# Cross-attention with covered waits taken out and a ring of 12 exponential tiles

**Trace summary.** The page is one execution under the profiler, slowest core; times in us unless marked ns, Lnnn a source line. Parts: engine busy times, 40 slices in busy tenths (PEclk is TensorE's granted clock), DMA queues, the critical chain, the costliest instruction groups (busy, mean ns, idle before and its releaser), DMA issues. The chain is left out here.

```text
span 3954.8 us, 61545 instructions
## 1 busy us (share of the span) xinstructions
PE 3238.0 (82%) x17440; PEld 2360.8 (60%) x17440; DVE 2597.3 (66%) x4543; ACT 1834.1 (46%) x4273; POOL 1315.5 (33%) x1166
## 2 busy tenths in 40 slices
PE   3777778786976999999999999999992999991499
PEld 2555666564764666666666666666651788771387
DVE  5666667674664766666666776766665665777853
ACT  2545445453443444444444444444443334766763
POOL 1223223231333555555555555555550110000000
PEclk9899898897997999999999999999995999996799
DMA  1000100001333111111111111111104445778874
GB/s 57 24 15 28 28 28 14 28 24 51 112 120 82 30 40 32 43 44 36 44 41 41 40 34 44 38 32 44 39 12 191 136 157 177 256 276 325 295 258 156
DMA packets 289129, 343.48 MB, mean 87 GB/s; under 512 B 137760, under 2 KB 162336, under 8 KB 287776
## 3 DMA queue, kind: packets, MB, share of 16 engines
q1 hardware_dynamic: 284608, 320.40, 25.7%
q0 software_dynamic: 4320, 20.97, 1.4%
HBM read 228.04 MB, written 113.25 MB: 86 GB/s over the span
## 5 line engine op out<-in xcount | busy, mean ns | idle before, releaser
L1451 DVE TENSOR_REDUCE b_neg_max<-b_max 112x1 fp32r<-112x750 f32 x512 | 480.2, 938 | 425.8 <-PE b_max L1257 422.2
L1537 POOL TENSOR_TENSOR b_summed<-b_summed,b_expo 125x448 f32<-125x448 f32 x512 | 623.3, 1217 | 379.6 <-ACT b_expo L1364 353.1
L1364 ACT ACTIVATE b_expo<-b_score 125x448 f32<-125x448 f32 x768 | 406.0, 543 | 571.1 <-PE b_score L1275 556.7
L1257 PE MATMUL b_max<-b_k_high,b_qs 128*112 128x512 f32 (+1 forms) x1024 | 305.3, 380 | 109.2 <-DVE b_neg_max L1451 109.0
L1286 PE MATMUL b_pv<-b_expo,b_v 125*64 125x224 f32 x3072 | 358.2, 370 | 0.0
L709 POOL TENSOR_TENSOR a_prob<-a_prob,a_inv_total 112x448 f32<-112x448 f32 (+1 forms) x128 | 164.7, 1308 | 479.3 <-DVE a_inv_total L659 479.3
L1257 PEld LDWEIGHTS b_max<-b_k_high,b_qs 128*112 128x112 f32 x1024 | 149.5, 180 | 254.6 <-DVE b_neg_max L1451 153.4
L1274 PE MATMUL b_score<-b_qs,b_k_high 128*125 128x448 f32 x768 | 296.9, 387 | 0.3 <-DVE b_q_max L1458 0.2
L1275 PE MATMUL b_score<-b_q_max,b_k_low 68*125 68x448 f32 x768 | 284.3, 370 | 0.0
L1286 PEld LDWEIGHTS b_pv<-b_expo,b_v 125*64 125x64 f32 x3072 | 201.8, 139 | 117.6 <-issue 57.7
L67 PE MATMUL d_prod<-f_wd_high,f_d_ot_high 128*128 128x512 f32 x336 | 133.1, 396 | 138.5 <-DVE f_d_ot_low L2362 138.4
(11 more groups left out here) (301 smaller groups left out, 8654.0 us busy)
## 6 DMA issues: line engine op xcount, KB each, us to landing
b_q<-qn SPq DMA_DIRECT2D x512, 56.0 KB, 2.0
b_craw<-in_ctx_t_dram SPq DMA_DIRECT2D x96, 250.0 KB, 2.8
gate<-f_g_out SPq DMA_DIRECT2D x84, 256.0 KB, 2.0
f_g_in<-gate SPq DMA_DIRECT2D x42, 512.0 KB, 4.3
up<-f_g_out SPq DMA_DIRECT2D x84, 256.0 KB, 2.3
f_o_u<-up SPq DMA_DIRECT2D x42, 512.0 KB, 9.1
f_d_p<-gated SPq DMA_DIRECT2D x72, 256.0 KB, 4.3
f_d_u<-up SPq DMA_DIRECT2D x72, 256.0 KB, 4.6
```

What stands on the lines that cost most here:

```text
L1257: m = pe.matmul(max_bank[0:TQ, c0:c1], qs[:, h, q * TQ:(q + 1) * TQ], k_high[:, j, c0:c1], start=True, stop=True)
L1364: act.activation(expo[place(u, t)][:, :], score_bank[t % 2][0:CW, 0:2 * SEQ], ACT.Exp).then_inc(exp_done, 1)
L1451: dve.tensor_reduce(neg_max[:, s:s + 1], max_bank[0:TQ, 0:CTX], AX.X, ALU.max, negate=True).then_inc(max_done, 1)
L1537: pool.tensor_tensor(summed[u % 2][:, :], first_[:, :], second[:, :], ALU.add).then_inc(summed_done, 1)
```

**Old kernel.**

| what | value |
|---|---|
| median time | 3953.65 us |
| profiled execution: time, span | 3957.29 us, 3954.8 us |
| granted TensorE clock, mean of the span | 0.931 |
| busy in the span: PE, DVE, ACT, POOL | 82%, 66%, 46%, 33% |
| exponentials (ACT, L1364), 768 of them: busy | 406.0 us, 543 ns each |
| the same: idle just before them | 571.1 us, of which 556.7 us behind the scores (PE, L1275) |

**Computes.**

```python
q = (latent @ wq.T).reshape(B, S_q, H, D)      # H = 16, D = 64
k = (inputs @ wk.T).reshape(B, S_kv, HK, D)    # HK = 4
v = (inputs @ wv.T).reshape(B, S_kv, HK, D)
q = rmsnorm(q, q_norm_w)
k = rmsnorm(k, k_norm_w)
...
scores = jnp.einsum('bkgqd,bksd->bkgqs', q, k)
attn = jax.nn.softmax(scores.astype(jnp.float32), axis=-1).astype(q.dtype)
out = jnp.einsum('bkgqs,bksd->bkgqd', attn, v)
...
return out @ wo.T
```

**Change tried.** The ring of exponential tiles goes from 8 to 12 buffers. On TensorE, the waits for the low parts of queries and keys, for the shift and for the values are made at the first step of a unit or of four units, and the value products wait for exponentials once in three tiles. On ScalarE, the exponentials no longer wait for the ring's readers, the high parts of keys and queries no longer wait for the scores of the batch before, and the high part of the attention result waits for the output products once in four units. Waits for semaphores are instructions of their own in the program; no arithmetic changes and no step moves.

```diff
-        RING = 8
+        RING = 12
...
             def rough_scores(b, u, s):
...
-                pe.wait_ge(qt_low, at(b, 8, u + 1))
-                pe.wait_ge(kt_high, at(b, 6, 3 * (j // 2) + 3))
+                if s == 0:
+                    pe.wait_ge(qt_low, at(b, 8, u + 1))
+                    if u % 4 == 0:
+                        pe.wait_ge(kt_high, at(b, 6, 3 * (j // 2) + 3))
                 wait(pe, max_done, at(b, 32, 4 * u + s))
...
             def scores(b, u, t):
...
-                pe.wait_ge(shift_done, at(b, U, u + 1))
-                pe.wait_ge(kt_low, at(b, 6, 3 * (j // 2) + 3))
+                if t == 0:
+                    pe.wait_ge(shift_done, at(b, U, u + 1))
+                    if u % 4 == 0:
+                        pe.wait_ge(kt_low, at(b, 6, 3 * (j // 2) + 3))
                 wait(pe, exp_done, at(b, 48, 6 * u + t - 1))
...
             def weigh_values(b, u, t):
...
-                pe.wait_ge(exp_done, at(b, 48, 6 * u + t + 1))
-                pe.wait_ge(v_done, at(b, 2, j // 2 + 1))
+                if t % 3 == 0:
+                    pe.wait_ge(exp_done, at(b, 48, 6 * u + t + 3))
+                if t == 0 and u % 4 == 0:
+                    pe.wait_ge(v_done, at(b, 2, j // 2 + 1))
...
             def high_k(b, n):
...
-                if n % 3 == 0:
-                    wait(act, score_done, at(b - 1, 48, 24 * half + 24))
...
             def high_q(b, n):
...
-                wait(act, score_done, at(b - 1, 48, 6 * n + 6))
...
             def exponent(b, u, t):
...
-                if not (isinstance(b, int) and b == 0 and i < RING):
-                    act.wait_ge(ring_used, at(b, 48, i - RING + 1))
-                    act.wait_ge(summed_done, summed_to(b, (i - RING) // CT, (i - RING) % CT))
...
             def high_attn(b, u, _):
...
-                wait(act, wo_done, at(b - 1, 4, 2 * (u // 4) + 2))
+                if u % 4 == 0:
+                    wait(act, wo_done, at(b - 1, 4, 2 * (u // 4) + 2))
```

**Outcome.** The edit cost 1.0% of the run time.

The kernel after takes 3996.86 us (median of 6 runs, 3973.97 to 4005.3); the kernel before, in the runs beside it, 3951.4 us. The ratio is 1.010, 95% interval 1.007 to 1.0131: slower by about 1% (the two medians alone stand 1.0115 to 1). The profiled execution of after is its longest (4005.3 us, span 4003.5 us). The length of the runs goes with the mean granted clock of TensorE: 0.930 in the shortest, 0.921 in the longest.

The account below looks back on a forecast made before the run. TensorE was taken to set the pace in cross-attention, held by VectorE's maxima; hidden waits gave nothing, and 128 x 0.05 = 6 us, part given back to the maxima, led to 3948 us, between 3927 and 3957.

Parts of the forecast that it names:

- The waits on TensorE are hidden behind running products: Cross-attention: some 27 satisfied waits a unit leave TensorE, taken in while earlier products run, so removing them shows nothing there.
- a price of 0.095 us a record: TensorE's value products against sums: 0.76 us difference over 8 records; four records make 0.38 us.
- the 0.15 us left over in both: Cross-attention on TensorE: time beside the record price in value products and sums alike, read as hidden waits.
- About 6 us may be won where TensorE's queue is not ahead: Behind just-released products and transposes: 0.05 us a unit, 128 units, 6 us, part given back to the maxima wait.
- Nearly nothing in this stage waits for ScalarE, and no order of work changes, so its part is worth nothing: Cross-attention: ScalarE waits for TensorE's scores, 556.7 of 571.1 us; every removed wait is implied by an earlier one.
- The rival: TensorE runs ahead into a worse order of maxima, 3966 us: Cross-attention: TensorE meets VectorE's maxima in worse order, adding 0.1 us a unit to 0.85; chance of slower 0.08.
- the wait for the maxima: Cross-attention: TensorE's largest idle, before rough-score products, 0.85 us a unit, some 108 us over 128 units, not shortened.

**Why the prediction was wrong.**

The forecast was 3948 us, between 3927 and 3957, likely no change that can be measured; the kernel took 3996.86 us, 1% more.

The main cause: without its waits ScalarE no longer stands idle for some 2.2 us at the start of each batch. Its copy of the next batch's context comes that much earlier, GpSimd starts on it at once and meets a VectorE operation, which takes 1.37 us in place of 0.39. TensorE waits for what VectorE does next, 1.8 us a batch in place of 0.9, and its granted clock falls in more places of the batch (0.95 from 1400 to 2800 us, 0.98 before). What shows it: the whole change with that copy put behind the first exponential took 3948.06 us, with VectorE's operation and TensorE's wait back to 0.39 and 0.8 us; ScalarE's part with the ring of 12, and nothing of TensorE's, took 3993.84 us.

**The waits on TensorE are hidden behind running products.** Right. With them alone removed the kernel took 3950.33 us, ratio 0.9993 with an interval that holds 1, and the distances between products did not change. One step of the working could not have shown it, though: from 1.29 us for 12 value products and 0.53 us for 4 sums it drew a price of 0.095 us a record and pointed to the 0.15 us left over in both. Two unknowns fitted to two stretches always leave the same rest in both.

**About 6 us may be won where TensorE's queue is not ahead.** The size fits by luck, as no row priced it and the place is not borne out: TensorE's part alone keeps batches of 109.1 us and wins nothing that can be measured. With the copy put later the whole change wins about 0.1% (ratio 0.9989, interval 0.9978 to 1.0), and with ScalarE's idle restored by padding 0.17% (0.9983, interval 0.9973 to 0.9993), with most batches at 108.7 to 108.9 us in both. What these 0.2 to 0.4 us a batch come from was not separated.

**Nearly nothing in this stage waits for ScalarE, and no order of work changes, so its part is worth nothing.** This step failed: ScalarE's part with the ring took 3993.84 us by itself, 1.06% more than the kernel before. The step looked at the waits of the change and asked who waits for the exponentials. It did not ask what else ScalarE starts. The list of ScalarE's waits in the kernel before had the row, beside the waits for the scores:

```profile
ACT b_cpair_high L1325 <- issue: 28.9, 13, 2.3
```

That is 2.2 us in each of 13 batches before the context copies, and GpSimd's list had its echo:

```profile
POOL b_cpair_low L1518 <- ACT b_cpair_high L1325: 24.7, 13, 2.0
```

So GpSimd did wait for ScalarE. Each engine kept its own order; what changed was which operations of two engines overlap, and no semaphore guards that. VectorE's operation has both inputs in SBUF, as GpSimd's has; the operations before and after it read one input from PSUM, and took 0.39 us each time (0.386 to 0.394, 1400 to 2800 us, both kernels), while this one ranged from 0.39 to 1.38. The Trainium skill, "SBUF — State Buffer", section "Who interferes with whom", states that a VectorE instruction with two SBUF inputs contends with a GpSimd instruction that reads SBUF, and that the one which is issued second blocks. The trace agrees: with GpSimd 0.12 us ahead it took 1.37 us, with GpSimd 1.77 us behind 0.39.

**The rival: TensorE runs ahead into a worse order of maxima, 3966 us.** The side came true, not the way: TensorE's part alone showed no loss, and the wait for the maxima went from 0.85 to 0.81 us a unit.

**The clock was in no term of the sum.** Most of the loss lies there. Of the 3.83 us found in one batch, 0.90 is the longer wait and 2.93 is products at a lower clock behind two waits. With the three longest waits of a batch filled with spare products the clock of the stage was 1.00 and the same change took 3959.13 us, 37.7 us less. The kernel before has one fall of the clock in most batches, and the change in its longest run has three in nearly every batch. Between them lies a run of ScalarE's part alone (3979.27 us): TensorE's wait before the key transposes is 1.8 us in all its 13 batches, and they take 109.8 us with one fall, 111.5 with two, 112.6 with three. So the collision by itself costs some 0.7 to 1.0 us a batch (109.8 against 109.1 before and 108.8 in the whole change with the copy put later, each with one fall), and each further fall 1.1 to 1.7 us.

Which waits are followed by a fall stays open: behind the same wait of 1.8 us the clock was 1.00 in one batch of that run and 0.57 in another, and behind the wait of 2.36 us for a maximum it was 1.00 in one batch of the kernel before and 0.59 in another. What the runs show is that more falls come with the longer wait: the profiled executions of the four kernels with 1.8 us there, and TensorE's waits unfilled, have stage clocks of 0.95 to 0.97, those of the five with 0.8 or 0.9 us 0.98 to 0.99. It fits that the change's own runs spread from 3973.97 to 4005.3 us, with clocks from 0.930 to 0.921.

**Where the idle came from.** The ring of 12 is not it: alone it took 3952.19 us, with the idle in place. Waits put back as mere padding did not restore it with ScalarE's loop of 304 instructions beginning at instruction 841 of its built program (3980.79 us), and did with the same loop beginning at 888 as before the change (3946.78 us, 5 instruction packets a batch against none). So the idle goes with the fetching of the loop's code anew in every batch, and for a loop of this length its place decides. That a shorter loop is spared by its length was not shown: at 841 loops of 203, 251 and 304 instructions all ran without the idle, and no short one was run at 888. The Trainium skill, "Runtime: NRT & Kernel Launch", section "Instruction fetch mechanics", states that instructions are fetched in blocks of 256, that most engines keep two blocks, and that a branch to a target outside them stalls for a fetch. That fits the two runs: a loop of 304 lies in two such blocks or in three, by where it begins. Where the blocks begin was not measured, so this reason for the fetching is argued and not shown.

**What to carry to other kernels.**

Before taking waits or instructions out of an engine with slack, list what that engine starts, for every engine behind it, and not only who waits for the lines that are edited: an idle that looks free may keep two other engines apart. Read "issue" idle at the start of a loop as something that a program of another length or place can remove, and ask what will then run earlier. Where TensorE's clock stands near full with waits of some 2 us in between, as here, price a grown wait with and without slow products behind it: where the clock fell they cost more (1.41 us) than the wait had grown (0.90 us), and a wait elsewhere in the batch that had not grown cost 1.52 us besides.

**What the runs showed of the hardware that had not been expected.**

- A loop of ScalarE went with 5 instruction packets and 2.2 to 2.5 us of idle in each turn, or with none, by where it begins: 304 instructions at 888 and at 841.
- The same wait of TensorE was followed by a clock of 1.00 in one batch and a low one in another of the same kernel: 2.36 us for a maximum in the kernel before (1.00 and 0.59), 1.8 us before the key transposes with ScalarE's part alone (1.00 and 0.57).
- One VectorE operation took 0.39 or up to 1.38 us by what GpSimd did beside it, and that reached the end of the kernel through a wait of TensorE.
